# Filler product of TensorE left out of every step in which an expert runs

## The chip, the cores and the metric

The kernel runs on one core of a Trainium2 chip. Its time is the device time of one execution in microseconds. The kernel before took 6848.75 us (median of three executions, 6844.96 to 6854.31).

## What is computed

128 images pass a four-layer vision transformer, then an attention over 32 learned slices per head, and last a gated mixture of experts; only this last part is touched. There are 198 tokens of 128 numbers per image. For each image

```
x = layernorm(h)                              # h: 198 x 128
scores = softmax(mean(x over tokens) @ Wg + bg)   # 16 experts
e = argmax(scores)
h = h + scores[e] * (x @ We[e] + be[e])
```

All products are in float32. One expert, and so one 128 x 128 matrix and one bias row, serves all 198 tokens of an image.

## The kernel before, in words

The images stand in SBUF for the whole program, as H: 99 partitions (half the tokens of an image) by two halves per image by 128. Work goes by pairs of images, of which there are 64. The stages follow one another: patch embedding, four layers of attention and MLP, final norm, slice attention, and the stage of gate and experts, which lies from about 6584 us to the end.

In that last stage every engine has its own program of steps, written out by hand in the same order: step p, 78 of them (64 pairs and a lag of 14). All engines work through their programs strictly in order and meet at counting semaphores. LAG = 14, RUN = 8 and SLOTS = 16 are set on line 169.

TensorE's step p is `gate_step` (lines 1845 to 1857). It has three parts. **turn** (line 1816) transposes the four normed 99 x 128 pieces of pair p into a PSUM bank; it waits until ScalarE has normed that pair (`exp_normed`). **expert** (line 1829) runs for pair p - 14, so from step 14 on. Its sequencer first reads the two experts' numbers from SBUF into registers (`value_load`, line 1831), waits until VectorE has emptied the bank of two steps ago (`exp_added`, line 1832), then issues for each of the two images one bias product with 2 rows in use (line 1834) and two products of 128 x 99 by 128 x 128 (line 1836, recorded under line 1837, two records each as float32 goes in two passes). **keep_busy** (line 1841) is the filler: one product of the identity with 512 columns of expert weights, in a PSUM bank that nobody reads; no semaphore hangs on it. Each eighth step also has the small gate product (`logits`, line 1823).

VectorE's step p first adds pair p - 14's expert result to H (`gated`, line 1098), in two of eight steps picks experts (`choose`, `gate_of`), then takes mean and variance of pair p + 3 (line 1059), the shift of pair p + 2 (line 1065), the variance with epsilon of pair p + 3 (line 1071), and the statistics of pair p + 4 (line 1051). ScalarE's step p norms pair p + 1 (line 1336, waiting for that pair's shift) and copies pair p's transposes out of PSUM (line 1345). GpSimd takes one power per step (line 509). SyncE issues the stores of pair p - 14 and, once in eight steps, sends the gates and the experts' numbers through DRAM (lines 446 to 452).

TensorE's loop over the steps is in three parts: steps 0 to 15 written out, 16 to 47 in a hardware loop of 16 steps, 48 to 77 written out. `out_ok` is true where p is at least 14, and everywhere in the loop and behind it.

Of the kernel before, what the change touches and what calls it, by code (L numbers as in the profile page):

```python
# [5 lines left out]
def vit_slice_moe(nc, D, out):  # L6
# [31 lines left out]
    with ctx:  # L38
# [289 lines left out]
        def bank(i, rows, cols_):  # L328
            return ps[0:rows, i, 0:cols_]
# [1042 lines left out]
        def _(pe):  # L1372
# [443 lines left out]
            def turn(p, b):  # L1816
                pe.wait_ge(exp_normed, START + p + 1)
                pe.wait_ge(exp_normedT_in, START + p - 1)
                for t in range(4):
                    last = nc.tensor.transpose(ps[:, b, t * TT:(t + 1) * TT], zz[:, b, t, :], ident[0:TT, 0:TT])  # L1820
                last.then_inc(exp_normedT, 1)

            def logits(r, half):

                pe.wait_ge(exp_normedT_in, START + RUN * r + RUN)
                pe.wait_ge(gate_logits_in, START + r)
                nc.tensor.matmul(bank(4, GI, NE), sums[:, half, :], wg[:, :], start=True, stop=True).then_inc(gate_logits, 1)

            def expert(p, i, b):
                col = 2 * (i % SLOTS)  # L1830
                chosen = [pe.value_load(idxrow[0:1, col + k:col + k + 1], min_val=0, max_val=NE - 1) for k in range(2)]
                pe.wait_ge(exp_added, START + p - 1)
                for k, e in enumerate(chosen):
                    nc.tensor.matmul(ps[0:TT, 2 + b, 2 * k * DIM:(2 * k + 2) * DIM].rearrange("p (t n) -> p t n", t=2),
                                     ones2[:, :], biasr[:, ds(e, 1), :].to_broadcast([2, 2, DIM]), start=True, stop=False)
                    for t in (2 * k, 2 * k + 1):
                        last = nc.tensor.matmul(ps[0:TT, 2 + b, t * DIM:(t + 1) * DIM], zT[:, i % SLOTS, t * TT:(t + 1) * TT],
                                                we[:, ds(e, 1), :].rearrange("p a n -> p (a n)"), start=False, stop=t == 2 * k + 1)
                last.then_inc(exp_out, 1)

            def keep_busy(b):

                nc.tensor.matmul(bank(6 + b, 128, 512), ident[:, :], we[:, 0:4, :].rearrange("p e n -> p (e n)"),
                                 start=True, stop=True)
            def gate_step(p, i, r, turn_ok, out_ok, gates_ok):
                if out_ok and (i - LAG) % RUN == 0:

                    pe.wait_ge(g_in, START + 32 * ((p - LAG) // RUN if isinstance(p, int) else r + (i - LAG) // RUN - i // RUN + 1) + 32)
                if turn_ok:
                    turn(p, i % 2)  # L1850
                if gates_ok and i % RUN == 0:
                    logits(r, (i // RUN - 1) % 2)
                if out_ok:
                    if isinstance(p, int) and p == LAG:
                        pe.wait_ge(bias_split, 1)
                    expert(p - LAG, i - LAG, i % 2)
                keep_busy(i % 2)
            for p in range(SLOTS):
                gate_step(p, p, p // RUN - 1, True, p >= LAG, p >= RUN)
            with pe.Fori(1, NPAIR // SLOTS - 1) as it:  # L1860
                for i in range(SLOTS):
                    gate_step(it * SLOTS + i, i, it * 2 + (i // RUN - 1), True, True, True)
            for p in range(NPAIR - SLOTS, NPAIR + LAG):
                gate_step(p, p, p // RUN - 1, p < NPAIR, True, p < NPAIR + RUN)
# [79 lines left out]
```

## Time and profile before

| | us or share |
|---|---|
| median of three executions | 6848.75 |
| the profiled execution's own time | 6845.76 |
| its span, first to last instruction | 6844.0 |
| mean granted TensorE clock over the span | 0.964 |
| TensorE busy in the span | 6347.3 (93%) |
| VectorE, ScalarE, GpSimd busy | 81%, 65%, 34% |

Times in the views are microseconds from the span's start. A granted clock of 1.00 is 2.4 GHz, one of 0.50 is 1.2 GHz; a value in between is the mean of a stretch with both. PE stands for TensorE's products, PEld for its weight loads, which run beside the products. In a timeline the columns are start, length (of a group: from its first start to its last end), engine, line, operation, tiles and count; in brackets the idle time of the engine before it and what ended it, where "issue" is time for which the profile shows no other engine as the cause.

### The profile page before, as it was taken

Reading aid. Unit: us, or ns where it says so; the run is one execution under the profiler, and the core shown is the slowest. Engines: PE = TensorE matmul, PEld = TensorE weight load, DVE = VectorE, ACT = ScalarE, POOL = GpSimd, SP = SyncE. Lnnn points to the kernel's source line nnn. Section 1 sums busy time; section 2 is a strip of 40 time slices with the busy share of each in tenths; the row PEclk is TensorE's granted clock in tenths of the full one; section 3 lists DMA queues with packets and bytes.
Section 4 is the critical chain, followed back from the end, with each engine's and each line's share of the span. In section 5 each row is a group of like instructions: output and inputs, shape, how many; then the busy total and the mean of one; then the engine's idle time right before and its main releaser. Section 6 shows DMA issues by size and latency. Waiting matters only on the chain.

```text
span 6844.0 us, 206963 instructions
## 1 busy us (share of the span) xinstructions
PE 6347.3 (93%) x61394; PEld 5071.4 (74%) x61394; DVE 5544.4 (81%) x18001; ACT 4421.5 (65%) x9012; POOL 2350.4 (34%) x2063
## 2 busy tenths in 40 slices
PE   8899999998999999899999998999999806999989
PEld 8877777776777777677777776777777605888855
DVE  1288888887888887788888887888887797888855
ACT  2277777765777776577777765777776502555555
POOL 0022222263222223522222263222223584444432
PEclk9999999999999999999999999999999957999989
DMA  7644444302444441044444302444441000000002
GB/s 252 225 133 130 129 130 129 92 0 82 130 130 130 129 130 32 11 134 130 130 129 130 101 0 80 130 130 130 129 128 35 14 0 0 0 0 0 0 14 64
DMA packets 561048, 616.86 MB, mean 90 GB/s; under 512 B 85972, under 2 KB 511056, under 8 KB 560912
## 3 DMA queue, kind: packets, MB, share of 16 engines
q1 hardware_dynamic: 560914, 615.28, 30.2%
q8 instruction: 59, 0.97, 0.1%
q14 instruction: 75, 0.61, 0.0%
HBM read 394.28 MB, written 220.60 MB: 90 GB/s over the span
## 4 chain that ended last, share of the span: by engine, by line
PE 87%; DVE 4%; ACT 4%; issue 3%; DMA 0%; POOL 0%; SPq 0%; DVEq 0%; ACTq 0%; POOLq 0%
PE ps L1472 14%; PE ps L1447 13%; PE ps L1487 13%; PE ps L1624 6%; PE ps L1380 4%; PE ps L1513 4%; PE ps L1633 3%; PE ps L1528 3%; PE ps L1419 3%; PE ps L1412 3%; PE ps L1414 3%; ACT U L1253 2%; PE ps L1771 2%; PE ps L1676 2%; PE ps L1689 2%
## 5 line engine op out<-in xcount | busy, mean ns | idle before, releaser
L1178 ACT ACTIVATE U<-ps 99x396 f32<-99x396 f32 x4096 | 1992.7, 500 | 746.8 <-PE ps L1472 696.1
L728 DVE TENSOR_REDUCE mx<-ps 99x2 f32<-99x394 f32 x4096 | 2207.8, 563 | 236.6 <-PE ps L1447 206.3
L509 POOL TENSOR_TENSOR rstd<-ve,half 99x4 f32<-99x4 f32 x704 | 720.8, 1024 | 3514.0 <-DVE ve L699 2759.9
L1447 PE MATMUL ps<-QK 96*99 96x198 f32 x8192 | 1575.1, 284 | 13.5 <-DMA QK<-parts_d 9.6
L1472 PE MATMUL ps<-QK 112*99 112x198 f32 x8192 | 1572.3, 284 | 5.5 <-ACT QK L1168 3.7
L1447 PEld LDWEIGHTS ps<-QK 96*99 96x99 f32 x8192 | 1057.7, 167 | 337.7 <-issue 211.5
L1472 PEld LDWEIGHTS ps<-QK 112*99 112x99 f32 x8192 | 1039.9, 166 | 285.3 <-issue 125.4
L1487 PE MATMUL ps<-U 99*32 99x198 f32 (+1 forms) x16384 | 954.0, 338 | 0.5
L1487 PEld LDWEIGHTS ps<-U 99*32 99x32 f32 (+1 forms) x16384 | 392.0, 109 | 215.5 <-ACT U L1178 2.0
L1633 PE MATMUL ps<-w,U 128*99 128x128 f32 x4096 | 489.4, 273 | 0.0
L1633 PEld LDWEIGHTS ps<-w,U 128*99 128x99 f32 x4096 | 456.8, 166 | 1.2 <-issue 0.7
L1624 PE MATMUL ps<-yT,w 128*128 128x396 f32 x1024 | 403.9, 518 | 58.0 <-ACT yT L1245 58.0
L1168 ACT ACTIVATE QK<-ps 32x792 fp32r<-32x792 f32 x512 | 421.7, 824 | 18.1 <-PE ps L1460 5.3
L1253 ACT ACTIVATE U<-ps,cols 128x396 f32<-128x396 f32 x512 | 288.2, 589 | 163.3 <-PE ps L1624 161.5
L678 DVE SCALAR_TENSOR_TENSOR parts<-ps,cols,parts 128x396 fp32r<-128x396 f32 x512 | 319.6, 624 | 42.9 <-ACT parts L1147 38.7
L651 DVE BATCH_NORM_STATS2 bnst<-H 99x6 f32 (+1 forms) x1536 | 332.9, 280 | 24.0 <-POOL onec L558 16.7
L515 POOL TENSOR_TENSOR H<-H,fbrow 99x512 f32 (+1 forms) x256 | 325.1, 1270 | 73.5 <-DVE z L665 61.8
L515 POOL TENSOR_TENSOR H<-H,pbrow 99x512 f32 x256 | 329.4, 1287 | 40.3 <-POOL z L525 40.3
L1513 PE MATMUL ps<-ident,oraw 128*99 128x128 f32 x2048 | 325.6, 281 | 2.5 <-ACT oraw L1184 2.5
L665 DVE TENSOR_SCALAR z<-H,mv,rstd 99x128 f32 (+1 forms) x1024 | 286.1, 344 | 42.5 <-PE ps L1616 42.4
L1528 PE MATMUL ps<-wpj,onT 128*99 128x128 f32 x2048 | 309.2, 273 | 1.7 <-ACT onT L1190 1.7
L1624 PEld LDWEIGHTS ps<-yT,w 128*128 128x128 f32 x1024 | 177.0, 193 | 160.3 <-issue 78.3
(175 smaller groups left out, 11075.9 us busy)
## 6 DMA issues: line engine op xcount, KB each, us to landing
parts_d<-parts SPq DMA_DIRECT2D x256, 792.0 KB, 3.3
QK<-parts_d SPq DMA_DIRECT2D x1536, 99.0 KB, 2.2
QK<-parts_d SPq DMA_DIRECT2D x3072, 49.5 KB, 2.1
U<-in_patches SPq DMA_DIRECT2D x128, 588.0 KB, 4.5
out_h<-H SPq DMA_DIRECT2D x128, 96.0 KB, 1.8
w<-in_fc_w SPq DMA_DIRECT2D x8, 128.0 KB
wqkv<-in_qkv_w SPq DMA_DIRECT2D x4, 192.0 KB
wc<-in_conv_w SPq DMA_DIRECT2D x1, 384.0 KB
```

What stands on the lines that cost most here:

```text
L509: nc.gpsimd.tensor_tensor(rstd[:, b, :], ve[:, b, :], half[:, :], ALU.pow).then_inc(s_pw, 1)
L515: nc.gpsimd.tensor_tensor(H[:, ds(p * 4, 4), :], H[:, ds(p * 4, 4), :], row[:, :].unsqueeze(1).to_broadcast([TT, 4, DIM]), ALU.add).then_i ...
L728: nc.vector.reduce_max(mx[:, qt, 2 * t:2 * t + 2], bank(S_BANK + u % 2, TT, W2).rearrange("p (e m) -> p e m", e=2)[:, :, 0:VT], AX.X).then ...
L1178: nc.scalar.activation(PT[:, v, :], bank(T_BANK + v % 2, TT, W2), ACT.Exp, scale=SCALE).then_inc(probs_ready, 1)
L1253: nc.scalar.activation(gT[:, b, c, :], bank(2 + c, 128, W2), ACT.Gelu, bias=cols[:, 6 + c:7 + c]).then_inc(mlp_gelu, 1)
L1447: last = nc.tensor.matmul(ps[0:TT, S_BANK + u % 2, e * NT:(e + 1) * NT], QK[0:96, b, t, 0, jj * NT + qt * TT:jj * NT + (qt + 1) * TT], QK[ ...
L1472: last = nc.tensor.matmul(ps[0:TT, T_BANK + v % 2, e * NT:(e + 1) * NT], QK[0:112, sb_, t, 1 + e, sj * NT + kt * TT:sj * NT + (kt + 1) * T ...
L1487: last = nc.tensor.matmul(ps[32 * i:32 * i + 32, O_BANK, g * NT:(g + 1) * NT], Vx[0:K, vb, 2 * vj + kt, 4 * g + i, :], PT[0:K, 2 * w + i / ...
L1513: last = nc.tensor.transpose(ps[0:TT, R_BANK, (2 * qt + g) * DIM:(2 * qt + g + 1) * DIM], oraw[:, g * NT + qt * TT:g * NT + (qt + 1) * TT] ...
L1528: last = nc.tensor.matmul(ps[0:TT, R_BANK, qt * DIM:(qt + 1) * DIM], onT[:, qt * TT:(qt + 1) * TT], wpj[:, :], start=True, stop=True)
L1624: nc.tensor.matmul(bank(2 + c, 128, W2), w1[:, c * 128:(c + 1) * 128], yT[:, :], start=True, stop=True).then_inc(mlp_hidden, 1)
L1633: last = nc.tensor.matmul(ps[0:TT, 4 + b, t * DIM:(t + 1) * DIM], gT[:, b, c, t * TT:(t + 1) * TT], w2[:, c, :], start=(c == 0), stop=(c = ...
```

## The change

The filler is issued only in steps in which no expert runs, so in steps 0 to 13; in steps 14 to 77, 64 of them, it is left out. Nothing else differs.

```diff
                     if isinstance(p, int) and p == LAG:
                         pe.wait_ge(bias_split, 1)
                     expert(p - LAG, i - LAG, i % 2)
-                keep_busy(i % 2)
+                if not out_ok:
+                    keep_busy(i % 2)
             for p in range(SLOTS):
                 gate_step(p, p, p // RUN - 1, True, p >= LAG, p >= RUN)
```

## Rows read from the trace of the kernel before

**Rows 1.** Chain that ended last, 6578 to 6844 us: shares by line
```profile
by line: PE ps L1837 29.4%; PE ps L1843 20.3%; PE ps L1834 14.3%; issue 10.9%; PE ps L1820 6.8%; ACT x1e L1336 6.8%; ACT zT L1345 2.6%; PE ps L1771 1.3%; DVE bnst L1051 0.8%; ACT Lw L1329 0.7%; ACT wo L1326 0.7%; DVE H L1098 0.7%; DVE mv L1
```

**Rows 2.** Groups by line, the filler: count, busy us, mean ns
```profile
L1843 PE MATMUL ps<-we,ident 128*128 128x512 f32 x156 | 86.1, 636 | 0.0
```

**Rows 3.** Timeline of the stage's middle: two steps at the full clock
```profile
6733.22 0.16 PEld L1834 LDWEIGHTS ps<-wo,ones 2*99 2x99 f32 x1 [0.84 <-issue]
...
6734.91 1.02 PE L1843 MATMUL ps<-we,ident 128*128 128x512 f32 x2
...
6735.25 0.88 DVE L1098 SCALAR_TENSOR_TENSOR H<-ps,gateb,H 99x256 f32 x2 [1.41 <-PE ps L1837]
...
6735.78 0.51 PE L1820 MATMUL ps<-ident,x1e 99*128 99x99 f32 x4
...
6736.21 0.16 PEld L1834 LDWEIGHTS ps<-wo,ones 2*99 2x99 f32 x1
...
6736.62 1.65 ACT L1336 ACTIVATE x1e<-H,gshift,rstd 99x128 f32 x4 [1.38 <-DVE gshift L1065]
...
6738.34 0.14 PEld L1820 LDWEIGHTS ps<-ident,x1e 99*128 99x128 f32 x1 [0.24 <-ACT x1e L1336]
...
6739.81 0.16 PEld L1834 LDWEIGHTS ps<-wo,ones 2*99 2x99 f32 x1 [0.73 <-issue]
```

**Rows 4.** Timeline, the filler in steps 17, 33, 35 and 63
```profile
6642.89 1.02 PE L1843 MATMUL ps<-we,ident 128*128 128x512 f32 x2
...
6698.22 1.02 PE L1843 MATMUL ps<-we,ident 128*128 128x512 f32 x2
...
6707.52 1.02 PE L1843 MATMUL ps<-we,ident 128*128 128x512 f32 x2
...
6800.44 1.02 PE L1843 MATMUL ps<-we,ident 128*128 128x512 f32 x2
```

**Rows 5.** Timeline of steps 14 to 16, at the lower clock
```profile
6627.46 0.52 PE L1834 MATMUL ps<-wo,ones 2*99 x1 [1.13 <-issue]
...
6630.44 1.92 PE L1843 MATMUL ps<-we,ident 128*128 128x512 f32 x2
6630.77 0.88 DVE L1098 SCALAR_TENSOR_TENSOR H<-ps,gateb,H 99x256 f32<-99x256 f32 x2 [5.01 <-PE ps L1837]
...
6632.03 1.65 ACT L1336 ACTIVATE x1e<-H,gshift,rstd 99x128 f32<-99x128 f32 x4 [3.56 <-DVE gshift L1065]
...
6632.15 0.87 PE L1820 MATMUL ps<-ident,x1e 99*128 99x99 f32 x4
...
6632.95 0.53 PE L1834 MATMUL ps<-wo,ones 2*99 x1
...
6638.21 0.36 PE L1834 MATMUL ps<-wo,ones 2*99 x1
```

**Rows 6.** Busy us by engine (PE first) and granted clock, stretches of 4 us
```profile
6612.00:6616.00 4.00, 3.10 (x14) 1.40 (x14) 2.91 (x28) 4.00 (x17) 2.01 (x2) 1.00 0.00 0
...
6628.00:6632.00 4.00, 4.00 (x11) 2.52 (x12) 1.23 (x9) 0.48 (x4) 0.00 (x0) 0.50 0.00 0
...
6704.00:6708.00 4.00, 4.00 (x18) 2.33 (x17) 2.13 (x15) 2.27 (x8) 1.01 (x1) 0.77 0.21 51
```

**Rows 7.** Timeline of the fall in step 34, TensorE's products
```profile
6699.72 0.56 PE L1820 MATMUL ps<-ident,x1e 99*128 99x99 f32 x4 [0.47 <-ACT x1e L1336]
...
6701.21 0.35 PE L1834 MATMUL ps<-wo,ones 2*99 x1 [0.93 <-issue]
6701.49 0.68 PE L1837 MATMUL ps<-we,zT 128*99 x4
...
6702.39 1.14 PE L1837 MATMUL ps<-we,zT 128*99 x4
```

**Rows 8.** Timeline, the first bias product of steps 63 and 77
```profile
6798.74 0.35 PE L1834 MATMUL ps<-wo,ones 2*99 x1
...
6836.32 0.35 PE L1834 MATMUL ps<-wo,ones 2*99 x1
```

## The prediction

> **What bounds the stage now.** I looked first at the chain that ended last. In the last stage it lies on TensorE nearly throughout, and the filler of line 1843 holds 20.3% of it [rows 1]. The grouped lines say what it costs there: 156 records, two per product, 86.1 us in the records, 636 ns in the mean [rows 2]. From these two views one would take the whole filler off the time. So I read next the timeline of two steps in the middle, where the reader is to follow one thing: what the expert's start waits for [rows 3]. I call the first bias product of a step the expert's start.
>
> From one expert's start at 6733.22 to the addition of its result on VectorE at 6735.25 are 2.03 us; from there over mean, shift and variance to ScalarE's norm at 6736.62 are 1.37; the norm takes 1.65, to 6738.27; TensorE's turn begins loading 0.07 later, at 6738.34; and its sequencer (turn, the two register reads, the wait) reaches the next expert at 6739.81, 1.47 on. The sum is 6.59 us, and it spans two steps, because VectorE's step p makes the shift of pair p + 2. So two such loops run, one through the even and one through the odd steps, and each gives 6.59 / 2 = 3.30 us a step. **The filler is in none of their links.** It lies in TensorE's order of work: filler 0.87 (6734.91 to 6735.78), turn 0.43, expert 1.69, together 2.99. So in these rows one step is 2.99, packed with TensorE's work, and the other 3.60, with "issue" ahead of the expert. Their sum is the loop's. Without the filler the packed step would get shorter and the other longer.
>
> Over the whole middle, steps 17 to 63, a step takes a little more: from filler to filler 157.55 us for 46 steps, of which the 9.30 of steps 34 and 35 go off, as the clock fell there; 148.25 / 44 = 3.37 [rows 4], 0.07 above the loop, for the expert choice and the gate products in two or three of eight steps. From step 64 on nothing is turned any more, the loop is gone, and TensorE's own work sets the pace: 37.58 us for 14 steps, 2.68 each, of which the filler is 0.87 [rows 8].
>
> **The clock.** The other thing that I read is the granted clock. Between 6612 and 6616, with a turn and a filler in each step and no expert, it is 1.00 though TensorE is busy only 3.10 of 4 us [rows 6]. It falls in two places of this stage. In step 34 the filler of step 33 ended at 6699.09 (6698.22 and 0.87) [rows 4]; then came one turn and, with pauses of 0.47 and 0.93, most of one expert, and within that expert four records take 1.14 us where the four before took 0.68 [rows 7]. The stretch behind shows 0.77 [rows 6]. Step 14 goes the same way: the turn, a pause of 1.13, then the expert at 2.98 instead of 1.69, the clock at 0.50 [rows 5, 6]. After that two experts, two fillers and a turn ran without pause at 1.2 GHz before an expert's bias product was back at 0.36 from 0.53 [rows 5]. So what preceded each fall is a step whose filler was missing or late: a turn, the sequencer's pause, an expert. That is just what every step of the changed stage does from step 14 on. I take it therefore that the clock falls at 6627, as it does now, and does not come back, since what brought it back contained the fillers.
>
> **The change, part by part.** It removes 64 products of 512 columns and adds and moves nothing; no semaphore, DMA or queue of SyncE or GpSimd is touched. Fourteen fillers stay, so everything up to 6627 stays as it is.
>
> At 2.4 GHz, the filler in steps 17 to 63 costs nothing, since the loop hides it: 1.69 + 0.43 = 2.12 us of TensorE's work would stand in a loop of 3.30. If the loop were shorter than 2.99, the filler would count. The pause in TensorE's sequencer, which the filler now partly covers, is a link of the loop already and is not paid twice.
>
> At 1.2 GHz I take the links from steps 14 to 16 [rows 5]. Expert's start to addition is 3.31 us (6627.46 to 6630.77), 1.28 more than at the full clock. The turn takes 0.80 (6632.15 to 6632.95), still below the sequencer's 1.47. The rest is not TensorE's and stays, and the one VectorE stretch in these rows, 1.26, differs little from the 1.37 before. The loop becomes 6.59 + 1.28 = 7.87, or 3.94 a step, with the 0.07 of above 4.01. TensorE's own work, 2.98 + 0.80 = 3.78, fits.
>
> The sum, from the expert's start in step 14 at 6627.46, which stays:
> - Step 63 now starts its expert at 6798.74 [rows 8]. After the change: 6627.46 + 49 x 4.01 = 6823.95, so **25.2 us later**. This holds what is won in steps 14 and 15, whose fillers of 1.71 each (6630.44 to 6632.15) ran at the lower clock, and in step 34.
> - Steps 63 to 77 take 37.58 us now [rows 8]. At 2.98 an expert, one behind the other, 41.7: **4.1 us more**. Register reads go on ahead while an expert runs, so I add nothing for them.
> - From the last expert's start to the end nothing changes but its own length, 2.98 instead of 1.69: **1.3 us more**. The last filler is beside VectorE's last addition and costs nothing now.
>
> Together 30.6 us. The profiled execution took 6845.76, so 6876.4; it lies 3.0 below the median of the runs shown, and against that median the forecast is **6879 us**, 0.45% slower.
>
> Bounds: if the loop gave way and TensorE's work alone set the middle at 3.78, it would be 11.3 us less. If the sequencer's 1.47 stood bare ahead of each expert's 2.98, 4.45 a step, the middle would take 21.6 more and the last 14 steps 20.6 more. I stay near the loop, since in step 15 the expert follows the turn with no pause [rows 5]; the far upper end I count in little. The forecast's own range is 6868 to 6890.
>
> **Rivals.**
> *The clock holds.* Mechanism: only a real standstill of TensorE takes the clock away, and without the filler the engine pauses no longer than about 1.2 us a step (3.30 less 2.12). Then the middle stays at 3.37; steps 14 to 16 gain 3.0 (6627.46 + 7.76 from the links of rows 5, the sequencer's 1.47 and the 0.07 included, is 6635.2 in place of 6638.21); the fall in step 34 is gone, 9.30 - 2 x 3.37 = 2.6; and the last 14 steps drop from 2.68 towards the expert's 1.69. Between that and no gain at all I take 1.80, for a first weight load and some issue: 12.3. Together 17.9 less, 6831 us, faster. It decides if the clock stays at 1.00 behind step 16. For it speaks the stretch at 3.10 of 4 [rows 6], which is hardly busier than a step without filler would be; against it the fall in step 34, with no pause over 0.93 [rows 7]. The Trainium skill (page "TensorE: Matmul & The Clock Gate", section "Why this matters for your kernels") would avoid throughput drops in mid-kernel by leaving no long idle gap between bursts of matmuls; by that rule the changed stage keeps its clock and the time is this rival's. By that rule step 34 should not have fallen either, so here the trace disagrees with it. Chance 0.08.
>
> *The clock goes up and down.* Experts alone bring it back at times, above all from step 64 on, where they run without pause. At half of either price, (30.6 - 17.9) / 2 = 6.4 more, 6855 us. Against it: in steps 14 to 16 it took experts and fillers together [rows 5]. Chance 0.08.
>
> *The chain's share is the price.* All 64 fillers come off at 0.87, 55.7 less, 6793 us. Against it: the pair of 2.99 and 3.60 [rows 3]. Chance 0.02.
>
> **How the numbers follow.** The forecast has 0.82. About 0.2%, 13.7 us, is what a measurement of this kernel can tell from no change. All of the forecast's range is slower than that. Of the holding clock I count 0.06 as faster and 0.02 as same, should the last steps gain little; with the last rival faster has 0.08. Same has 0.02 and the 0.08 of the changing clock, 0.10. The range reaches from 6858, with a middle near TensorE's bound, to 6894, with some of the sequencer's pause bare.
>
> **What would show it.** Right: no record of line 1843 after step 13; a granted clock of 0.50 from 6627 to the end; experts of 2.98 each; starts in the middle near 4.0 apart, and near 3.0 in the last 14 steps; VectorE's wait for TensorE longer by some 0.6 a step. Wrong: a clock of 1.00 in the middle would mean that the turns and experts hold it by themselves; steps of 3.8 that the loop was not the bound; steps over 4.3 that the sequencer's reads lie bare.

## The result, and the profile after

The changed kernel took 6881.8 us (median of five executions, 6881.16 to 6884.03) against 6846.94 before (five, 6843.1 to 6854.31): 34.9 us more, ratio 1.005 with a 95% interval of 1.0036 to 1.0065. The forecast was 6879.

The chain that ended last, in the last stage of the changed kernel, by line:

```profile
by line: PE ps L1837 46.5%; PE ps L1834 20.0%; PE ps L1820 8.2%; issue 7.5%; ACT x1e L1336 5.5%; DVE H L1098 2.6%; ACT zT L1345 2.3%; PE ps L1771 1.2%; PE ps L1761 0.7%; ACT Lw L1329 0.7%; ACT wo L1326 0.6%; DVE bnst L1051 0.5%; POOL rstd L
```

The filler's 20.3% [rows 1] are gone and the experts' products have taken more than that: line 1837 from 29.4 to 46.5% and line 1834 from 14.3 to 20.0%. Some stretches say why. In such a row stand the stretch and its length, the busy time and count of TensorE's products, its weight loads, VectorE, ScalarE and GpSimd, then the granted clock, the DMA engines' busy share and GB/s:

```profile
6612.00:6616.00 4.00, 3.81 (x13) 2.27 (x14) 2.47 (x21) 4.00 (x17) 2.02 (x2) 0.57 0.00 0
6620.00:6628.00 8.00, 4.86 (x23) 2.23 (x22) 5.20 (x40) 8.00 (x31) 3.39 (x4) 1.00 0.03 5
6628.00:6632.00 4.00, 2.87 (x11) 2.04 (x10) 0.00 (x0) 2.27 (x10) 0.65 (x1) 0.66 0.00 0
6640.00:6680.00 40.00, 37.48 (x141) 27.86 (x140) 22.70 (x142) 21.39 (x77) 9.13 (x10) 0.50 0.20 49
...
6780.00:6820.00 40.00, 38.61 (x144) 28.29 (x143) 22.27 (x139) 23.59 (x87) 10.07 (x10) 0.50 0.20 50
6829.00:6873.00 44.00, 43.34 (x142) 29.81 (x141) 12.01 (x35) 0.92 (x6) 0.00 (x0) 0.50 0.26 64
```

The clock falls at step 14 as before [rows 5], and then stays at 1.2 GHz to the end. (It had been down from 6612 as well, for a short while in this execution, among the first steps, which have their fillers; there it came back.) The last row is to be kept in mind: TensorE is busy 43.34 of 44 us there, with nothing but experts and one small gate product, and the clock doesn't come back.

A timeline of steps in the middle answers to [rows 3]. Its bias products of 6736.67, 6740.45 and 6744.61 are the starts of three experts:

```profile
6736.67 0.53 PE L1834 MATMUL ps<-wo,ones 2*99 x1 [0.85 <-DVE H L1098]
...
6739.66 0.87 PE L1820 MATMUL ps<-ident,x1e 99*128 99x99 f32 x4
...
6740.04 0.88 DVE L1098 SCALAR_TENSOR_TENSOR H<-ps,gateb,H 99x256 f32 x2 [2.65 <-PE ps L1837]
...
6740.45 0.53 PE L1834 MATMUL ps<-wo,ones 2*99 x1
...
6741.41 1.65 ACT L1336 ACTIVATE x1e<-H,gshift,rstd 99x128 f32 x4 [2.60 <-DVE gshift L1065]
...
6743.23 0.77 PEld L1820 LDWEIGHTS ps<-ident,x1e 99*128 99x128 f32 x4
...
6744.61 0.53 PE L1834 MATMUL ps<-wo,ones 2*99 x1 [0.30 <-issue]
```

One step is packed with TensorE's work (6736.67 to 6740.45, 3.78 us), the other waits (4.16), and the sum, 7.94, is the two-step loop at the lower clock: 3.37 from the expert's start to the addition, 1.37 to the norm, 1.65 of norm, 0.17 to the turn's weight load and 1.38 to the expert. The pattern of before, 2.99 and 3.60, is there again at other lengths. Of the last 14 steps:

```profile
6828.67 0.53 PE L1834 MATMUL ps<-wo,ones 2*99 x1
...
6846.00 0.53 PE L1834 MATMUL ps<-wo,ones 2*99 x1
6847.56 0.53 PE L1834 MATMUL ps<-wo,ones 2*99 x1
6849.12 0.53 PE L1834 MATMUL ps<-wo,ones 2*99 x1
6851.41 0.52 PE L1834 MATMUL ps<-wo,ones 2*99 x1 [0.66 <-issue]
...
6873.26 0.53 PE L1834 MATMUL ps<-wo,ones 2*99 x1
```

There are two bias products in each expert, so a plain step is 3.12 (6846.00 to 6849.12). At 6851.41 stands a pause of 0.66, in step 70, the first that needs the gates of the last eight pairs.

The difference between the two profiled spans, 6882.2 less 6844.0, divides like this. Step 14's expert starts at 6629.26, 1.8 later than in the trace of before; nothing that the change touches lies ahead of it (in the traces of all kernels here it starts between 6624.55 and 6629.26), and the profiled execution was the slowest of the five. From there to step 63's expert it is 199.41 in place of 171.28, 28.1 more. Steps 63 to 77 take 44.59 in place of 37.58, 7.0 more. From the last expert's start to the end it is 9.0 in place of 7.6, 1.3 more.

### The profile page after: what moved, and what is told of

Read it like the earlier page. It is cut to its first block, busy times and chain, and to the rows that moved or that the text cites. A ratio compares the mean times of both kernels' runs of the same rounds, so it can differ in the third digit from the quotient of the medians.

```text
span 6882.2 us, 206707 instructions
## 1 busy us (share of the span) xinstructions
PE 6394.8 (93%) x61266; PEld 5123.2 (74%) x61266; DVE 5545.0 (81%) x18001; ACT 4428.0 (64%) x9012; POOL 2353.0 (34%) x2063
## 4 chain that ended last, share of the span: by engine, by line
PE 87%; DVE 4%; ACT 4%; issue 3%; DMA 0%; POOL 0%; SPq 0%; DVEq 0%; ACTq 0%; POOLq 0%
PE ps L1472 14%; PE ps L1447 13%; PE ps L1487 12%; PE ps L1624 6%; PE ps L1380 4%; PE ps L1513 4%; PE ps L1633 3%; PE ps L1528 3%; PE ps L1419 3%; PE ps L1412 3%; PE ps L1414 3%; PE ps L1837 2%; ACT U L1253 2%; PE ps L1771 2%; PE ps L1676 2%
```

## The experiments

Where not said otherwise the kernels are edits of the kernel before. Gains and losses are against the runs of the kernel before on the same chip.

**Is it pauses of TensorE, or the dense product, that decides the clock?** The same filler with 2 of 128 rows in use, from step 14 on:

```diff
+            def two_rows(b):
+                nc.tensor.matmul(bank(6 + b, 128, 512), ident[0:2, :], we[0:2, 0:4, :].rearrange("p e n -> p (e n)"),
+                                 start=True, stop=True)
...
-                keep_busy(i % 2)
+                if out_ok:
+                    two_rows(i % 2)
+                else:
+                    keep_busy(i % 2)
```

> From step 14 on the filler has the same 512 columns but only 2 of 128 rows in use, so TensorE is occupied for the same time. Theory that the dense filler is what keeps the clock: 0.50 from about 6627 us on; TensorE's own order then sets the pace, 2.98 + 0.80 + 1.71 = 5.49 us a step in the middle (98 us more than before), about 4.75 in the last 14 (29 more), about 6975 us. Theory that pauses of TensorE take the clock away: no pause is added, clock and time as before, 6847 us.

Measured: 7001.43 us against 6846.76, ratio 1.0227 (1.021 to 1.0244). Two stretches, busy time by engine and granted clock, and some of the timeline (the filler is on line 1847 there):

```profile
6640.00:6680.00 40.00, 40.00 (x108) 21.45 (x107) 15.99 (x99) 16.29 (x58) 7.05 (x7) 0.50 0.15 37
...
6930.00:6980.00 50.00, 50.00 (x125) 27.77 (x125) 9.33 (x28) 0.40 (x2) 0.00 (x0) 0.50 0.16 41
```

```profile
6624.55 0.35 PE L1834 MATMUL ps<-wo,ones 2*99 x1 [1.12 <-issue]
...
6627.45 2.07 PE L1847 MATMUL ps<-we,ident 2*128 2x512 f32 x2
...
6702.39 0.53 PE L1834 MATMUL ps<-wo,ones 2*99 x1
...
6705.51 2.07 PE L1847 MATMUL ps<-we,ident 2*128 2x512 f32 x2
...
6707.51 0.62 PEld L1820 LDWEIGHTS ps<-ident,x1e 99*128 99x128 f32 x4 [1.50 <-issue]
...
6708.37 0.53 PE L1834 MATMUL ps<-wo,ones 2*99 x1
```

TensorE is busy 40.00 of 40 us, and the clock is 0.50 from 6625 to the end. It fell in step 14, behind a pause of 1.12 and ahead of the first thin product at 6627.45, and step 14 is where it falls in every kernel here. So this run doesn't tell whether a pause is needed for the fall. It shows that with the thin product the clock doesn't come back though no pause follows, and that the busy row doesn't tell which clock one gets. The step is 5.98 (6702.39 to 6708.37) where 5.49 was expected: expert 3.12, filler 2.01, turn 0.85. The turn's first weight load comes only when the filler is done.

**How much of the filler does the loop hide?** Two fillers in each step from step 14 on (`keep_busy(i % 2)` a second time under `if out_ok:`).

> From step 14 on two fillers of 512 columns in place of one. Theory of the two-step loop: TensorE's order is 2.12 + 1.74 = 3.86 us a step, above the loop, so the middle goes from 3.37 to about 3.86 (23 us more), the last 14 steps from 2.68 to 3.55 (12 more), steps 14 and 15 by 3; about 6886 us, clock 1.00. Theory that the filler's whole time is on the path: 64 x 0.87 = 56 us more, 6903 us.

Measured: 6878.3 against 6846.76, ratio 1.0046 (1.0029 to 1.0063), 31.5 more. TensorE has no gap any more and keeps its clock:

```profile
6700.00:6740.00 40.00, 40.00 (x194) 24.38 (x192) 23.89 (x148) 24.06 (x86) 10.55 (x11) 1.00 0.22 54
```

Steps 17 to 63 take 3.87 on the mean, 3.86 was worked out; the last 14 take 3.52. The middle's second filler costs 3.87 - 3.37 = 0.50 of its 0.87: the loop holds the rest. (3.37 is the mean of before at the full clock; with the fall in step 34 left in it is 3.42.) The theory of the loop is borne out, that of the chain's share is not.

**The loop itself.** The two register reads go ahead of the turn, in 7 of 8 steps (where a step begins with the wait for new gates they stay):

```diff
-            def expert(p, i, b):
+            def picked(i):
                 col = 2 * (i % SLOTS)
-                chosen = [pe.value_load(...) for k in range(2)]
+                return [pe.value_load(...) for k in range(2)]
+
+            def expert(p, i, b, chosen):
+                chosen = chosen or picked(i)
...
+                chosen = picked(i - LAG) if out_ok and (i - LAG) % RUN else None
                 if turn_ok:
                     turn(p, i % 2)
```

> The filler as before; TensorE's sequencer reads the two experts' numbers ahead of the turn in place of behind it, in 7 of 8 steps. Theory of the two-step loop: the link of 1.47 us from turn to expert shrinks by about 1, the loop to some 5.6 us for two steps, below TensorE's own 2.99 a step, so the middle falls from 3.37 to about 3.05 us, 15 us less, with every step packed; the last 14 steps stay at 2.68; about 6832 us. Theory that TensorE's work with the filler is the bound in the middle: no step gets shorter, 6847 us.

Measured: 6833.54 against 6842.43, ratio 0.9986 (0.9976 to 0.9995). In the timeline (bias products on line 1837 there, the filler on 1846):

```profile
6728.55 1.02 PE L1846 MATMUL ps<-we,ident 128*128 128x512 f32 x2
...
6728.98 0.14 PEld L1820 LDWEIGHTS ps<-ident,x1e 99*128 99x128 f32 x1 [0.24 <-ACT x1e L1336]
...
6729.41 0.51 PE L1820 MATMUL ps<-ident,x1e 99*128 99x99 f32 x4
...
6729.85 0.16 PEld L1837 LDWEIGHTS ps<-wo,ones 2*99 2x99 f32 x1
...
6731.54 1.02 PE L1846 MATMUL ps<-we,ident 128*128 128x512 f32 x2
```

From the turn's weight load to the expert it is 0.87 where it was 1.47 [rows 3], half of that (to 6729.41) behind the filler before it, and the plain step is 2.99 again and again, TensorE's own work. The mean of steps 17 to 63 is 3.21 and not the 3.05 that was hoped for: the clock still fell once, at 6760, and steps of 3.1 to 3.6, a few longer ones too, stand beside the packed ones. The same edit on the changed kernel:

> The changed kernel (no filler from step 14 on) with the same reads ahead of the turn. Theory of the forecast: the clock stays at 0.50; the loop falls below TensorE's own 2.98 + 0.80 = 3.78 us at that clock, so the middle goes from 4.07 to about 3.85, 11 us less than the changed kernel, the last 14 steps stay at 3.12 to 3.2; about 6871 us. Rival: what made the changed kernel slower is the register reads that no filler covers any more; then the time comes back to that of before, 6847 us or less.

Measured: 6872.67, 30.2 more than the 6842.43 of before. The clock is 0.50 from 6627 on:

```profile
6640.00:6680.00 40.00, 39.30 (x145) 28.79 (x145) 23.67 (x148) 24.59 (x89) 10.58 (x11) 0.50 0.23 57
```

Steps 17 to 63 take 3.89 in place of 4.07, most of them TensorE's 3.78. The rival falls: the reads that lay bare are not what the change cost.

**Which of the fillers are worth their time?** Left out only in the last 14 steps (`if turn_ok:` ahead of `keep_busy`):

> The filler is left out only in the last 14 steps, in which experts run and nothing is turned. Middle as before, 3.37 us a step at 2.4 GHz. Theory that experts alone don't keep the clock: it falls soon after step 64 and the last 14 steps take 3.0 to 3.2 us in place of 2.68, with the last expert 6 to 8 us more than before, about 6854 us. Theory that TensorE keeps its clock as long as it has no pauses: steps of about 1.8 us, 12 us less, about 6835 us.

Measured: 6848.68 against 6846.76, ratio 1.0003 (0.9994 to 1.0013), no difference. Neither theory had it. A timeline around step 70, SyncE's queue among it:

```profile
6809.26 0.36 PE L1834 MATMUL ps<-wo,ones 2*99 x1
...
6810.19 0.35 PE L1834 MATMUL ps<-wo,ones 2*99 x1
...
6810.76 0.29 SPq L452 DMA_DIRECT2D idxrow<-idx_d  x1
...
6811.08 0.35 PE L1834 MATMUL ps<-wo,ones 2*99 x1
...
6815.86 0.52 PE L1834 MATMUL ps<-wo,ones 2*99 x1 [3.81 <-issue]
```

and the stretches before and behind, with the clock:

```profile
6800.00:6810.00 10.00, 9.79 (x55) 6.38 (x53) 4.95 (x18) 0.40 (x2) 0.00 (x0) 1.00 0.33 82
6816.00:6836.00 20.00, 20.00 (x65) 13.75 (x65) 5.26 (x12) 0.00 (x0) 0.00 (x0) 0.50 0.20 51
```

Experts alone, 1.79 apart, keep 2.4 GHz here. But at that pace step 70 comes too early for the gates of the last eight pairs, whose numbers are only being fetched at 6810.76; TensorE stands for 3.81, the clock falls, and what was won goes back at 3.12 a step. So in the next kernel these gates are chosen in step 64, stored there and fetched back in step 66:

```diff
-                if gated and i % RUN == 2:
+                last = isinstance(p, int) and p >= NPAIR
+                if gated and i % RUN == (0 if last else 2):
                     gates_out(r, (i // RUN - 1) % 2)
-                if gated and i % RUN == 3:
+                if gated and i % RUN == (2 if last else 3):
                     gates_back(r, (i // RUN - 1) % 2)
```

(and `choose`, `gate_of` and `gate_exp` at remainder 0 for these pairs).

> No filler in the last 14 steps, as in e2, and the gates of the last eight pairs are chosen, stored and fetched back one to two steps earlier, so that step 70 needn't wait for them. Theory that experts one behind the other keep the clock and that e2's fall came from the pause of 3.8 us at step 70: no pause, clock 1.00 to the end, the last 14 steps at about 1.8 us, 12 us less than before, about 6835 us. Theory that experts alone lose the clock: it falls in these steps all the same, 3.12 us a step from there on, 6847 to 6854 us.

Measured: 6833.83 against 6842.43, ratio 0.9987 (0.9977 to 0.9997). The last 14 steps take 1.96 on the mean, and the clock holds to the end:

```profile
6814.00:6824.00 10.00, 9.55 (x54) 6.43 (x52) 4.59 (x11) 0.00 (x0) 0.00 (x0) 1.00 0.45 111
```

The first theory is borne out. All of this together:

> e7 and the reads of e5 together: the filler only in steps 0 to 63, gates of the last pairs early, register reads ahead of the turn. If both gains hold and are independent: 12 and 15 us less than before, about 6820 us. If packed steps of 2.99 in the middle upset the rest: that of e7 alone.

Measured: 6831.2 against 6842.43, ratio 0.9984 (0.9975 to 0.9994), the lowest median of the kernels, though its interval and those of e5 and e7 overlap. The profiled execution took 6823.89, with 3.21 in the middle and 1.98 in the last 14 steps, but it is the fastest of ten, which reach to 6837.22, and its step 14 began 2.1 us earlier than that of before, ahead of anything the edits touch. The sum of the two gains was not had on the median. What the other executions lost isn't known, as they left no trace.

**A filler of half the columns** (256, `we[:, 0:2, :]`) from step 14 on:

> From step 14 on the filler has 256 columns in place of 512. Theory of the forecast (the two-step loop hides the filler in the middle, and a filler in each step keeps the clock at 2.4 GHz): granted clock 1.00 from about 6640 us on; steps 17 to 63 stay at 3.37 us; the last 14 steps fall from 2.68 to 2.25 us, 6 us less, and steps 14 and 15 give 2 more; about 6839 us. If half a filler doesn't keep the clock: steps of 2.98 + 0.80 + 0.86 = 4.64 in the middle, 3.98 at the end, about 6922 us. Theory that the chain's share is the price: 64 x 0.43 = 27 us less, 6820 us.

Measured: 6857.43 against 6846.76, ratio 1.0015 (1.0005 to 1.0024): slower, and a miss. Two stretches:

```profile
6660.00:6700.00 40.00, 30.06 (x185) 21.75 (x183) 26.96 (x169) 26.30 (x96) 11.12 (x12) 1.00 0.24 60
...
6818.00:6840.00 22.00, 22.00 (x67) 14.28 (x67) 5.26 (x12) 0.00 (x0) 0.00 (x0) 0.50 0.19 47
```

In the middle it went as expected: the clock mostly holds and a step is 3.43 on the mean, as before, with the half filler no faster. (From step 17's expert to step 33's, at 1.00 in both traces, it takes 54.7 us where before took 55.3; on the path, 16 halves of a filler would have given 6.9.) In the last 14 steps it is 2.22, until step 70 pauses for its gates, the clock falls, and from there it is 3.98. With the early gates and reads of e8:

> e8 with a filler of 256 columns in steps 14 to 63. In e5 and e8 TensorE's own order (2.99 a step) set the middle, so now the filler counts: 2.99 less 0.43 is 2.56, and what is left of the loop about 2.8; the middle falls from 3.21 to about 3.0 us on the mean, 10 us less than e8, if the clock holds as it mostly did in the middle of e1; about 6815 us. If it falls: steps of about 4.6 us at 1.2 GHz, 6870 us or more.

Measured: 6839.45 against 6844.88, ratio 0.9988 (0.9979 to 0.9998), executions from 6824.81 to 6849.63; no gain over e8. In the profiled one the clock is at 0.50 in five stretches (27 us behind step 14, then 14, 10, 10, and from 6816 to the end), with steps of 4.6. So in this run the half filler kept the clock only part of the time. The last of the five lies among experts without fillers, which had been at 2.4 GHz (two stretches and the timeline between them; bias products on line 1839 there):

```profile
6802.00:6815.00 13.00, 12.15 (x70) 8.43 (x69) 6.32 (x22) 0.40 (x2) 0.00 (x0) 1.00 0.38 98
6816.00:6835.00 19.00, 19.00 (x62) 13.10 (x63) 5.81 (x14) 0.00 (x0) 0.00 (x0) 0.50 0.26 65
```

```profile
6813.75 0.35 PE L1839 MATMUL ps<-wo,ones 2*99 x1 [0.84 <-issue]
```

A pause of 0.84 in step 70 stands ahead of that fall. So the early gates alone don't secure the clock in the last steps.

**What brings it back?** The filler in steps 0 to 13 and 64 to 77 only:

> The filler in steps 0 to 13 and 64 to 77, none in the middle. Theory of the forecast: the middle as in the changed kernel, clock 0.50, 4.07 us a step. At step 64 the fillers come back. If experts and fillers together bring the clock back, as behind step 14 of the kernel before: two to four steps of 3.12 + 1.71 = 4.8 us, then 2.65, about 6883 us. If they don't: 14 steps of 4.8, about 6905 us.

Measured: 6877.89 against 6844.88, ratio 1.0047 (1.0031 to 1.0063). The middle is that of the changed kernel, 4.07 a step. The timeline from step 64's filler to step 65's expert:

```profile
6834.22 1.92 PE L1843 MATMUL ps<-we,ident 128*128 128x512 f32 x2
6836.06 0.53 PE L1834 MATMUL ps<-wo,ones 2*99 x1
6836.52 0.75 PE L1837 MATMUL ps<-we,zT 128*99 x4
6837.20 0.36 PE L1834 MATMUL ps<-wo,ones 2*99 x1
```

One filler between experts, and within the next expert the four records of the two products take 0.75 in place of 1.17: the clock is back, and the steps are 2.90 and then 2.65 (2.99 once, in step 69). In the changed kernel experts alone went on for 44 us without it.

## Why the prediction came out, point by point

*The loop hides the filler in the middle.* Shown. A second filler costs 0.50 of its 0.87 there (e4); half a filler less gives 0.6 us in 16 steps at the full clock (e1); with the reads off the loop the step becomes TensorE's own 2.99 (e5), and 3.78 at the lower clock (e6). VectorE's wait for TensorE ahead of line 1098 grew from 1.16 to 1.80 us a step over steps 17 to 63, close to the 0.6 that was forecast.

*The clock falls at step 14 and does not come back.* Shown by the changed kernel itself, 0.50 in every stretch from 6629.3 to the end. The ground given has two halves. That fillers were there whenever the clock returned is borne out: in e9 one filler brought it back, and in e3 a thin product without a pause did not. That a step whose filler is missing or late loses the clock is too wide: in e2 and e7 experts without fillers, 1.79 apart, kept it. Ahead of each fall that is followed here stands a pause of TensorE, as the prediction's rows had it too: 1.13 in step 14, 0.93 in step 34 [rows 5, 7], 3.81 in e2, 0.84 in e10; and in e4, with no pause, the clock didn't fall again. But a pause alone doesn't decide it either, as this one in the trace of before left the clock at 1.00:

```profile
6666.12 0.35 PE L1834 MATMUL ps<-wo,ones 2*99 x1 [1.17 <-issue]
```

What takes the clock away is not settled by this; that dense fillers bring it back is shown.

The Trainium skill (page "TensorE: Matmul & The Clock Gate", section "Why this matters for your kernels") would avoid throughput drops in mid-kernel by leaving no long idle gap between bursts of matmuls. The stop of 3.81 us in e2, in which the clock fell, agrees with it; step 14, where it fell behind pauses of no more than 1.13 us, disagrees.

*The sum.* The middle was mis-sized: 28.1 us measured where the forecast had 25.2, because a step took 4.07 and not 4.01. The loop is 7.94 and not 7.87, as the first link is 3.37 where 3.31 was read from one step, and the expert choice and gate products add some 0.1 a step where 0.07 was carried over. The last 14 steps were the term furthest off in proportion, 7.0 measured for 4.1. The forecast put "2.98 an expert, one behind the other"; but 2.98 was read between an expert and a filler, whose weight load began at 6630.23 in the trace of before, 0.21 ahead of its first product at 6630.44 [rows 5]; a bias product and its load begin together (both at 6629.02 there). Between an expert and the next one's bias product it is 3.12, which makes 2.0 of the 2.9; the rest is step 70, 3.85, waiting for its gates, and the gate product of step 64. The last expert's 1.3 is as forecast. The two terms make 5.8 us of the profiled spans; between the medians, 34.9 against the forecast's 30.6, it is 4.3, and the executions scatter by more than the rest. That the forecast of the time lies only 2.8 off is partly luck, as before came out 1.8 lower over five executions than over the three that the forecast started from.

*The rivals.* The clock did not hold, nor go up and down. The mechanism of the first rival, that only a standstill takes the clock, failed at step 14, where it fell behind pauses of no more than 1.13. But the price that it gave the last 14 steps, about 1.80 each, is what e2 and e7 have where nothing waits (1.79). Of the third rival the sign alone is enough: 64 fillers fewer made the kernel slower.

*Left open.* Which pauses lose the clock, and which don't, is not known, nor how dense a filler has to be. The executions of e8 and e10 scatter, and one of each left a trace.

## What to carry to other kernels

A product that nobody reads can be free in the timeline and still carry the clock: before one is taken out, ask which wait ends last in each stretch (here a loop over VectorE and ScalarE that never meets the filler), and what TensorE's rate will be without it. The share of the chain that lies on an instruction is not its price; the pairs of short and long steps showed the slack. And a step that gets faster should be followed to the next thing it will wait for: the last 14 steps could run at 1.96 us on the mean in place of 2.68, but only once the gates had been fetched earlier.

## What the runs showed that was not expected

The same run of experts, one behind the other, kept 2.4 GHz where it began there (e7: 1.00 between 6814 and 6824 us) and stayed at 1.2 GHz where it began there (the changed kernel: 0.50 over 44 us). So which level one gets depended on what came before, and one filler was enough to bring the higher one back (e9), while in e10 it fell behind a pause of 0.84 us. And a product with 2 rows in use, on the busy row about as long as the dense one, left the clock at 0.50 for over 370 us (e3).
